# A lookup and pair-interaction kernel: ids by DMA as int16, gathers turned by VectorE, new orders

### What does this kernel compute?

```python
e = stack([tbl_f[ids[:, f]] for f in range(40)], axis=1)              # 512 x 40 x 32
z = einsum('bke,kef,bkf->bk', e[:, I], W, e[:, J])                    # 512 x 780
h = concatenate([z, dense_ctx], axis=1)                               # 512 x 796
h = maximum(h @ W_top1 + b_top1, 0)                                   # 512
h = maximum(h @ W_top2 + b_top2, 0)                                   # 256
y = h @ W_top3                                                        # 512 x 1
```

### What was edited?

- The ids of the looked-up fields come from DRAM as int16, already repeated over 128 partitions, in four loads of 512 KB; the spreading on TensorE and its conversion by ScalarE are gone. The first table is loaded from ScalarE's queue.
- All gathers read one joined table. VectorE adds each table's first row to the ids first, and a gather takes 32 samples of each of a quad's four fields. A quad is then turned by one VectorE transpose of 32x32 blocks, straight into the embeddings, in place of four TensorE transposes and a ScalarE copy.
- VectorE makes 23 one-hots and ScalarE 13 (27 and 9 before). 24 of VectorE's products are copied out of PSUM by ScalarE first (19 before), and GpSimd's five are other ones.
- TensorE runs 13 products of a constant column before its first look-up.
- A map waits for its banks half by half, and a sum waits for its two products one after the other.
- All four orders and the bank string are new.

```diff
-TENSOR_ORDER = ("iilllllilllllllllllimmtllmlslmllllllsmssmsmsmtllslmsllmlsmslmlllsmsmsmsmsmtsmmm1mssmsssmstm1mssmmmss"
-                "m1m1smssmtsmssmmsm1smssm1ms1mtsmssmmmmssm1mssmssmssms")
-VECTOR_ORDER = ("roooooorooooooooooroowwwwowoowowrwwwwwwwowwoowoowwwwwwwwwwwwwwwwwwwwwwwwwwwwwwwwwwwwwwwwwwwwwwwwwwww"
-                "wwwwawwwawwawwwwwwwwwwwwwwwwwa")
-SCALAR_ORDER = ("IIoIIoIILLIILooLooLozoocLcccLzccc1cL1zcccc11LczccccLzcccccccz")
-POOL_OPS = [82, 84, 88, 89, 92]
+TENSOR_ORDER = ("lllllllllllllllllllllllmllmlsmlmssmslmlsmsmsllmllmsmllmlsmsmsmssmsmsmsm1smssmsmsm1msmssm1m1msmsmsmss"
+                "mssmsm1mssm1msmsms1msmssmmmsmssmsmsmsms1sms")
+VECTOR_ORDER = ("rooooorooooooooroooooorowwowtowwwwwowwwwwwtwwwwwwwwwwwwwwwwtwwwwwwwwwwwwwwwtwwwwwwwwwwwwwwwwtwwwwwa"
+                "wwwwwawwwwtwawwwwwwwwwwwwwwwwwa")
+SCALAR_ORDER = "ooooLLoooLoooooozLcccczc1cc1z1cccccz1cccccczcccccccccczc"
+POOL_OPS = [77, 82, 86, 93, 95]
+WARM_UPS = 13
+WARM_BANK = 7
...
+            sp.dma_start(idx[:].rearrange("p two k a -> p (two k a)"), ids).then_inc(ids_loaded, 16)
+            load_hot_ids(0)
             sp.dma_start(vocab[:], vocab_rows).then_inc(vocab_loaded, 16)
             load_table(1)
+            load_hot_ids(1)
             load_weights(1)
...
-            pool.wait_ge(ids_loaded, 16)
-            for k, q in enumerate(GATHERED_AT):
-                for r, f in enumerate(QUAD_FIELDS[q]):
-                    for c in range(CHUNKS):
-                        nc.gpsimd.indirect_dma_start(
-                            rows[:, k, c, r, :], None, tables[f], bass.IndirectOffsetOnAxis(ap=idx[:, c, f:f + 1], axis=0)
-                        ).then_inc(gathered[k], 16)
+            pool.wait_ge(idx_ready, 1)
+            for k in range(len(GATHERED_AT)):
+                for a in range(BLOCKS):
+                    nc.gpsimd.indirect_dma_start(
+                        rows[:, k, a, :], None, table_rows_all, bass.IndirectOffsetOnAxis(ap=idx_all[:, k, a:a + 1], axis=0)
+                    ).then_inc(gathered[k], 16)
...
+            def turn(q):
+
+                k = GATHERED_AT.index(q)
+                dve.wait_ge(gathered[k], 16 * BLOCKS)
+                nc.vector.transpose(emb[:, q, :], rows[:, k].rearrange("p a d -> p (a d)")).then_inc(turned, 1)
+
+            nc.vector.memset(warm[:], 1.0).then_inc(warm_ready, 1)
+            dve.wait_ge(ids_loaded, 16)
+            nc.vector.tensor_tensor(idx_all[:], idx[:, 0], idx[:, 1], ALU.add).then_inc(idx_ready, 1)
...
                 for i in range(SLOTS):
+                    if i % 2 == 0:
+                        banks_free(("map", g), i // 2)
...
-                pe.wait_ge(weighted, by_vector(2 * b + 1))
-                if by_pool(2 * b + 1) > by_pool(2 * b - 1):
-                    pe.wait_ge(weighted_pool, by_pool(2 * b + 1))
                 for t in range(SLOTS * b, SLOTS * (b + 1)):
+                    if t % 2 == 0 and t // 2 in POOL_OPS:
+                        pe.wait_ge(weighted_pool, by_pool(t // 2))
+                    elif t % 2 == 0:
+                        pe.wait_ge(weighted, by_vector(t // 2))
...
+            pe.wait_ge(warm_ready, 1)
+            for _ in range(WARM_UPS):
+                nc.tensor.matmul(ring_ps[:, WARM_BANK, :], warm[:].to_broadcast([P, P]), warm[:].to_broadcast([P, BATCH]),
+                                 start=True, stop=True)
```

More of the change, by code:

```diff
@@ L21 @@
 BF16 = mybir.dt.bfloat16
+I32 = mybir.dt.int32
+I16 = mybir.dt.int16
 F16 = mybir.dt.float16
-I32 = mybir.dt.int32
 ALU = mybir.AluOpType
@@ L34 @@
 QUADS = FIELDS // SLOTS
+BLOCKS = BATCH // DIM
 CTX = 16
@@ L47 @@
 HOT_AT = [0, 1, 3, 5]
-HOTS = SLOTS * len(HOT_AT)
 def quads():
@@ L98 @@
 TAIL = (4, 5, 6)
[L102 to L118 removed]
+TENSOR_ORDER = ("lllllllllllllllllllllllmllmlsmlmssmslmlsmsmsllmllmsmllmlsmsmsmssmsmsmsm1smssmsmsm1msmssm1m1msmsmsmss"
+                "mssmsm1mssm1msmsms1msmssmmmsmssmsmsmsms1sms")
+BANKS = ("0172345123401256734123456123456123456123456123456123456712346701673401670134016723470156012345012301"
+         "4562301234501723560123456734123467341234671234127563401256734125612345671256345667230145672340156012"
+         "35623012356230671254021")
+VECTOR_ORDER = ("rooooorooooooooroooooorowwowtowwwwwowwwwwwtwwwwwwwwwwwwwwwwtwwwwwwwwwwwwwwwwtwwwwwwwwwwwwwwwwtwwwwwa"
+                "wwwwwawwwwwtwawwwwwwwwwwwwwwwwwa")
+SCALAR_ORDER = "ooooLLoooLoooooozLcccczc1cc1z1cccccz1cccccczcccccccccczc"
+POOL_OPS = [77, 82, 86, 93, 95]
+COPIED_OPS = [27, 31, 33, 34, 36, 43, 47, 55, 57, 59, 61, 65, 68, 73, 74, 79, 81, 85, 87, 88, 91, 96, 97, 99]
+SCALAR_ONE_HOTS = [1, 6, 11, 16, 23, 28, 29, 30, 31, 32, 33, 34, 35]
+WARM_UPS = 13
+WARM_BANK = 7
 def within(g):
@@ L149 @@
 PE_STEPS = in_order(TENSOR_ORDER, {
-    "i": [("spread", h) for h in range(len(HOT_AT))],
     "l": [("hot", step) for step in HOT_STEPS],
-    "t": [("turn", q) for q in GATHERED_AT],
     "m": [("map", g) for g in range(len(GROUPS))],
@@ L156 @@
 })
-LANDINGS = [HOT_AT[what[0]] if kind == "hot" else what for kind, what in PE_STEPS
-            if kind == "turn" or kind == "hot" and what[1] == 0]
 DVE_STEPS = in_order(VECTOR_ORDER, {
@@ L163 @@
     "a": [("save1", (part, m)) for part in range(1, len(PARTS)) for m in range(M1)],
+    "t": [("turn", q) for q in GATHERED_AT],
 })
 ACT_STEPS = in_order(SCALAR_ORDER, {
-    "I": [("ids16", (h, half)) for h in range(len(HOT_AT)) for half in range(2)],
     "o": [("one_hot", HOT_STEPS[n]) for n in SCALAR_ONE_HOTS],
-    "L": [("land", q) for q in LANDINGS],
+    "L": [("land", h) for h in range(len(HOT_AT))],
     "c": [("copy", o) for o in ALL_COPIED],
@@ L186, in bank_users @@
             continue
-        banks[step] = [digits.pop(0) for _ in range(2 * 2 if kind in ("spread", "map") else 1)]
-        before[step] = list(dict.fromkeys(last[bank] for bank in banks[step] if bank in last))
+        banks[step] = [digits.pop(0) for _ in range(2 * 2 if kind == "map" else 1)]
+        before[step] = [list(dict.fromkeys(last[bank] for bank in banks[step][i:i + 2] if bank in last))
+                        for i in range(0, len(banks[step]), 2)]
         for i, bank in enumerate(banks[step]):
@@ L197, in pair_index, with build @@
     return i * FIELDS - i * (i + 1) // 2 + j - i - 1
-def build(nc, ctx_rows, ids, hot_ids, tables, hot_tables, w_pairs, consts, vocab_rows, w1, w2, out):
+def build(nc, ctx_rows, ids, hot_ids, table_rows_all, hot_tables, w_pairs, consts, vocab_rows, w1, w2, out):
     with ExitStack() as ctx:
@@ L209, in sem @@
             return ctx.enter_context(nc.semaphore(name))
-        idx = sb("idx", [P, CHUNKS, FIELDS], I32)
-        rows = sb("rows", [P, len(GATHERED_AT), CHUNKS, SLOTS, DIM])
+        idx = sb("idx", [P, 2, len(GATHERED_AT), BLOCKS], I32)
+        idx_all = sb("idx_all", [P, len(GATHERED_AT), BLOCKS], I32)
+        rows = sb("rows", [P, len(GATHERED_AT), BLOCKS, DIM])
+        warm = sb("warm", [P, 1], BF16)
         emb = sb("emb", [P, QUADS, BATCH])
@@ L218, in build @@
         vocab = sb("vocab", [P, 4 * MAX_TILES + 1])
[L219 to L225, removed]
+        consts_sb = sb("consts_sb", [P, GROUP * DIM + M1 + M2 + M2])
+        sel = consts_sb[:, :GROUP * DIM].rearrange("p (m d) -> p m d", d=DIM)
+        b1_sb = consts_sb[:, GROUP * DIM:GROUP * DIM + M1]
+        b2_sb = consts_sb[:, GROUP * DIM + M1:GROUP * DIM + M1 + M2]
+        w3_sb = consts_sb[:, GROUP * DIM + M1 + M2:]
         y_sb = sb("y_sb", [P, P])
@@ L233, in early_sb @@
                 return early.enter_context(nc.sbuf_tensor(name, shape, dt))
-            ids_sb = early_sb("ids_sb", [HOTS, BATCH + HOTS], I32)
-            ids_rows = early_sb("ids_rows", [HOTS, BATCH + HOTS], F16)
-            ids16 = early_sb("ids16", [P, len(HOT_AT), SLOTS, BATCH], F16)
+            ids16 = early_sb("ids16", [P, len(HOT_AT), SLOTS * BATCH], I16)
+            distance = early_sb("distance", [P, SLOTS * BATCH], F16)
             one_hot = early_sb("one_hot", [P, RING_ONE_HOT, SLOTS * BATCH], BF16)
-            distance = early_sb("distance", [P, SLOTS * BATCH], F16)
             table = early_sb("table", [P, RING_TABLE, SLOTS * MAX_TILES * DIM])
@@ L257, in build @@
         gathered = [sem(f"gathered{k}") for k in range(len(GATHERED_AT))]
-        hot_ids_loaded = sem("hot_ids_loaded")
-        ids_rows_done = sem("ids_rows_done")
-        spread_done = sem("spread_done")
+        hot_ids_loaded = [sem(f"hot_ids_loaded{h}") for h in range(len(HOT_AT))]
+        idx_ready = sem("idx_ready")
+        warm_ready = sem("warm_ready")
         table_loaded = [sem(f"table_loaded{h}") for h in range(len(HOT_AT))]
-        ids16_done = sem("ids16_done")
         rest_done = sem("rest_done")
         third_done = sem("third_done")
-        distance_done = sem("distance_done")
         one_hot_by_vector = sem("one_hot_by_vector")
@@ L268, in build @@
         one_hot_used = sem("one_hot_used")
+        distance_done = sem("distance_done")
         turned = sem("turned")
```

(96 more changed lines are left out.)

3 lines of the change are left out of this document (1 added, 2 removed).

### Where does the old version spend its time?

One profiled execution on the slowest core, in us unless ns is written; L12 is line 12 of the kernel. 1 busy time (PEld: TensorE's weight loads), 2 busy tenths in 40 slices (PEclk: granted clock), 3 DMA queues, 4 the chain that ended last, 5 costly groups with the idle time before them and its releaser, 6 DMA issues.

```text
span 183.6 us, 4748 instructions
## 1 busy us (share of the span) xinstructions
PE 169.2 (92%) x2056; PEld 47.1 (26%) x2056; DVE 148.7 (81%) x140; ACT 84.9 (46%) x78; POOL 115.1 (63%) x105
## 2 busy tenths in 40 slices
PE   2799989998899988989998999989999799999993
PEld 0244422411332311222222222122222122122330
DVE  0999999998989779999888996999988996870600
ACT  4999159889299912463025420451201842100511
POOL 2777877788787778788778887778800799200000
PEclk9999999999999999999999999999999999999999
DMA  5996600001000108700000000000000000000000
GB/s 163 354 408 272 214 14 15 15 11 18 14 16 11 18 12 281 259 17 11 12 17 14 11 14 14 16 11 14 14 4 4 0 4 0 4 0 4 0 0 0
DMA packets 7052, 10.47 MB, mean 57 GB/s; under 512 B 2020, under 2 KB 4584, under 8 KB 7032
## 3 DMA queue, kind: packets, MB, share of 16 engines
q1 hardware_dynamic: 3928, 8.56, 12.8%
q0 software_dynamic: 3072, 1.58, 4.9%
q10 hardware_dynamic: 32, 0.03, 0.1%
HBM read 10.17 MB, written 0.00 MB: 55 GB/s over the span
## 4 chain that ended last, share of the span: by engine, by line
PE 75%; DVE 14%; issue 4%; ACT 2%; DMA 2%; DVEq 0%; SPq 0%; ACTq 0%
PE ring_ps L626 22%; PE ring_ps L643 20%; PE ring_ps L652 14%; PE ring_ps L590 11%; DVE prod L333 11%; PE ring_ps L693 4%; PE ring_ps L618 3%; DMA table<-hot_table 2%; DVE one_hot L502 2%; DVE rest L488 1%; PE ring_ps L603 1%; ACT ids L410 1%; ACT copied L446 1%; PE ring_ps L572 1%; ACT h L480 0%
## 5 line engine op out<-in xcount | busy, mean ns | idle before, releaser
L398 POOL DMA_INDIRECT rows<-table,idx x96 | 101.2, 1054 | 31.7 <-issue 29.0
L333 DVE TENSOR_TENSOR prod<-ring_ps,emb 128x1024 f32<-128x1024 f32 x76 | 90.1, 1218 | 12.1 <-PE ring_ps L626 9.5
L626 PE MATMUL ring_ps<-emb,wall 32*64 32x512 f32 x720 | 49.6, 611 | 4.5 <-DVE prod L333 3.5
L643 PE MATMUL ring_ps<-prod,consts_sb 128*32 128x512 f32 x400 | 50.3, 600 | 1.0 <-DVE prod L333 0.7
L446 ACT ACTIVATE copied<-ring_ps 128x1024 f32<-128x1024 f32 x24 | 24.0, 1023 | 28.2 <-PE ring_ps L626 21.6
L333 DVE TENSOR_TENSOR prod<-copied,emb 128x1024 f32<-128x1024 f32 x19 | 25.4, 1350 | 1.2 <-ACT copied L446 1.1
L652 PE MATMUL ring_ps<-zt,w_sb 128*32 128x512 f32 x224 | 26.0, 595 | 0.0
L626 PEld LDWEIGHTS ring_ps<-emb,wall 32*64 32x64 f32 x720 | 11.1, 130 | 38.9 <-DVE prod L333 17.9
L333 POOL TENSOR_TENSOR prod<-copied,emb 128x1024 f32<-128x1024 f32 x5 | 13.7, 2780 | 10.0 <-ACT copied L446 10.0
L502 DVE TENSOR_SCALAR one_hot<-ids,vocab 128x2048 bf16<-128x2048 f16 x27 | 19.2, 760 | 0.3 <-PE ring_ps L590 0.3
L422 ACT ACTIVATE distance<-ids,vocab 128x2048 f16<-128x2048 f16 x9 | 18.0, 1999 | 1.9 <-PE ring_ps L590 1.5
(11 more groups left out here) (27 smaller groups left out, 61.3 us busy)
## 6 DMA issues: line engine op xcount, KB each, us to landing
rows<-table,idx POOLq DMA_INDIRECT x96, 2.3
w_sb<-w SPq DMA_DIRECT2D x3, 512.0 KB, 4.3
table<-hot_table SPq DMA_DIRECT2D x2, 640.0 KB
table<-hot_table SPq DMA_DIRECT2D x2, 512.0 KB, 4.3
wall<-w_pairs SPq DMA_DIRECT2D x2, 512.0 KB, 9.0
wall<-w_pairs SPq DMA_DIRECT2D x2, 384.0 KB, 7.2
w_sb<-w SPq DMA_DIRECT2D x1, 768.0 KB, 6.5
wall<-w_pairs SPq DMA_DIRECT2D x1, 640.0 KB
```

What stands on the lines that cost most here:

```text
L333: return eng.tensor_tensor(prod[:, o % RING_P], products, emb[:, slots:slots + 1, :].to_broadcast([P, 2, BATCH]), ALU.mult)
L398: nc.gpsimd.indirect_dma_start(rows[:, k, c, r, :], None, tables[f], bass.IndirectOffsetOnAxis(ap=idx[:, c, f:f + 1], axis=0)).then_inc(ga ...
L626: mm = nc.tensor.matmul(pair(("map", g), i // 2)[to, i % 2, :], wall[own, g, to], emb[own, stream, :], start=True, stop=True)
L643: mm = nc.tensor.matmul(bank(("z", k))[DIM * g:DIM * (g + 1), :], sel[:, m, :], prod[:, t // 2 % RING_P, t % 2, :], start=m == 0, stop=last)
```

### What were the times without the change?

| | before |
|---|---|
| timed, median of 3 | 185.57 us |
| span of the profiled execution | 183.6 us |
| TensorE busy | 169.2 us (92%) |
| VectorE busy | 148.7 us (81%) |
| GpSimd busy | 115.1 us (63%) |
| ScalarE busy | 84.9 us (46%) |
| chain that ended last, TensorE | 75% of the span |
| chain that ended last, VectorE | 14% of the span |

### Did it help?

The edit cost 3.0% of the run time.

The changed kernel takes 191.05 us (median of four runs, 189.98 to 192.02) and the kernel before 185.53 us beside it: 1.0295 times as long, interval 1.0273 to 1.0318. It is 5.5 us slower, where 2 us faster was forecast.

What follows compares the result with a forecast made beforehand. The prediction took TensorE and VectorE, nearly full, and under them GpSimd's 96 gathers without slack as bounds. From 185.57 us it took 1.2 (quad 9 mapped earlier) and 0.9 (waiting saved behind it): 183.5 us, range 181.0 to 186.4.

Steps and rivals of the forecast that it cites:

- 1 us or so of waiting that new orders may save: Behind quad 9, ten groups, eleven sums and layers took 45.4 us before; new orders may save about 1 us of waiting.
- 0.9 us in the sum: The saving of waiting behind quad 9 by new orders, as subtracted in 185.57 - 1.2 - 0.9.
- Most of what TensorE is freed of ends as a wait for the last gather: Up to quad 9, the gathers keep number and row size, so TensorE's freed time mostly becomes waiting; total 183.5 us.
- the 1.2 us by which quad 9 was to be mapped earlier: First map of quad 9 at about 137.0 us, against 138.22 before, after a last landing near 136.0.
- hardly moves: VectorE's load over the kernel: gains six transposes of 0.6 us each, loses four one-hots of 0.76 us.
- some 0.3 us later: Start of the gathers, after one more VectorE addition; the last would land near 136.0 us.
- Half-step waits … can bring TensorE and VectorE to quad 9 earlier: Ahead of quad 9, half-step waits can bring both engines there earlier; no size of its own given.
- Warm-up products: Named with half-step waits as able to bring TensorE and VectorE to quad 9 earlier; no size of its own.
- The rival's int16 fear: Look-ups: int16 compares at about 2.4 us, not 0.76, for 23 one-hots; a third ends at 189 us; slower 0.19.
- Its other branch: VectorE stalls in its fixed order for gathers or for int16 ids crowding the early DMA; chance of slower 0.19.

### Why was the prediction wrong?

The main cause is the part that the prediction gave the least thought: the new orders, with the banks and the choice of operations that go with them. With all other parts of the change in place and the gathers started early, the kernel takes 190.26 us with the new ones and 185.28 us with the old, 5.0 us apart. Late gathers cost too, and the two losses overlap: with the gathers late in both, new and old orders are 2.9 us apart (191.05 and 188.15). So how the 5.5 us divide depends on which is undone first; undoing the late gathers alone gave 0.8 us, less than the four runs of the changed kernel lay apart (189.98 to 192.02).

- **The step that failed: "1 us or so of waiting that new orders may save", 0.9 us in the sum.** The prediction let the new orders save time behind quad 9 and put no price on them anywhere. They cost 5.0 us with early gathers and 2.9 us with late ones. Behind the start of quad 9's first product there were 45.8 us in the changed kernel (143.90 to 189.7) where there had been 44.1 (139.48 to 183.6). The other 4.4 us of the two profiled executions' difference were lost ahead of it.
- **"Most of what TensorE is freed of ends as a wait for the last gather": false, and with it the 1.2 us by which quad 9 was to be mapped earlier.** Quad 9's first product began 4.4 us later (143.90 against 139.48). The prediction took the gathers as what sets the pace. The trace of the kernel before shows no engine waiting for a gather at all. The prediction also put the last landing too late, near 135.7 us, one microsecond ahead of its use at 136.64: it added the 2.3 us from issue to landing to the end of the gather, but they count from its start. In the changed kernel a gather that ended at 117.05 us released the transpose waiting for it at 118.47, 1.4 us behind its end; by that, the last gather before (132.10 to 133.41) landed near 134.8, an estimate, 1.8 us ahead of its use. With plain loads in place of all gathers the changed kernel took 189.59 us and the one before 184.95, only 0.5 us less than with them. That a transfer lands shortly ahead of its use can come of an order built around it, and does not show that it is the bound.
- **That VectorE's load "hardly moves": right, and it did not decide.** Its busy time is 150.1 us against 148.7. A transpose took 0.71 us (0.6 estimated), and with all six left out from the kernel without gathers the time stayed (189.91 against 189.59). Over one stretch of 45.5 us VectorE had 1.1 us less to do and only waited that much longer.
- **That the gathers would start "some 0.3 us later": mis-sized.** They started 2.24 us later. The addition of 0.26 us was in the sum; what it left out was that the load of the ids (4.2 us to landing and not 2.2) shares the DMA with a 512 KB table load issued at the same moment on another queue. With the table put behind the ids on the same queue they landed after 1.9 us and the first gather started at 3.25 us. Under the new orders this gave 0.8 us (191.05 to 190.26), under the old ones 2.9 us (188.15 to 185.28): there VectorE had stood 2.5 us ahead of the first gathered quad's transpose. The last gather is late by more than the first, 4.4 us, as the chain of gathers itself grew by 2.2 us (103.4 us busy against 101.2). The Trainium skill's page "DMA: Bandwidth & Descriptors", section "Queues, rings and completion order", says that each DMA engine takes turns between the queues it has work for; by that rule, the traces agree: 4.2 us beside the table load on another queue, 1.9 us ahead of it on the same one.
- **"Half-step waits … can bring TensorE and VectorE to quad 9 earlier": right in sign.** With whole waits put back the changed kernel took 193.21 us, 2.2 us more. Warm-up products brought nothing that the trace shows, though no run leaves them out: they ended at 5.64 us, TensorE stood idle until the first look-up at 8.39, and the granted clock was at the lower level (1.2 GHz) from 7.9 to 14.7 us. Groups of four look-up products ran 0.43 us apart in that time, and in the kernel before, which has no warm-up products, they did so until 13.8 us.
- **The rival's int16 fear did not come true** (758 ns for a one-hot against 760). Its other branch, VectorE stalling in its fixed order for gathers, came in part: VectorE stood 2.24 us ahead of quad 8's transpose. With the gathers early that wait was gone, for 0.8 us in all.

What inside the orders costs the 5.0 us is settled in part. It is spread over the whole kernel: 1.4 us up to the 26th product, and 3.7 us over the rest of the products. ScalarE's 13 one-hots of 4.0 us are part of the first: halving each, in the kernel without gathers and transposes, gave 1.6 us. The chain that ended last is ScalarE's for 26% of the span under the new orders and 8% under the old, both with early gathers. For the rest the trace shows VectorE idle 15.3 us ahead of its products against 9.2, ended by maps and copies. Whether TensorE's string, the banks or the 24 copied products bring this was not tried one by one. TensorE's granted clock does not carry it: in those runs of the two kernels whose mean granted clock was 0.980 to 0.982, the new orders took 190.0 and 190.2 us, the old ones 185.1 to 186.7.

### What carries over to other kernels?

When a change brings new orders along with new mechanisms, run the new mechanisms in the old order before judging either: here the mechanisms together came out even (185.28 against 185.37 us) and the order lost five microseconds. Arrival shortly ahead of use is no proof of a bound: see whether any engine waits for the transfer, and take it away to see what is left. A short load that others wait for goes ahead of the long ones, not beside them on another queue.

### What did the runs show of the hardware?

In these traces a gather that starts while VectorE multiplies two inputs from SBUF is held until that product has ended. From the timeline of the changed kernel, gathers and products just ahead of quad 8's landing:

```profile
109.28 0.95 POOL L404 DMA_INDIRECT rows<-table_rows_all,idx_all  x1 [0.30 <-issue]
...
110.42 1.23 DVE L334 TENSOR_TENSOR prod<-copied,emb 128x1024 f32<-128x1024 f32 x1
110.53 1.94 POOL L404 DMA_INDIRECT rows<-table_rows_all,idx_all  x1 [0.30 <-issue]
...
111.56 1.22 DVE L334 TENSOR_TENSOR prod<-ring_ps,emb 128x1024 f32<-128x1024 f32 x1
...
112.71 1.23 DVE L334 TENSOR_TENSOR prod<-copied,emb 128x1024 f32<-128x1024 f32 x1
112.77 1.99 POOL L404 DMA_INDIRECT rows<-table_rows_all,idx_all  x1 [0.30 <-issue]
```

A gather takes 0.94 us, and 1.94 or 1.99 us where it starts just after a product of the "copied" kind (both inputs in SBUF) has begun. All 13 gathers over 1.0 us after 60 us of this trace, and all 10 of the kernel before, overlap such a product, and the 13 end 0.81 or 0.82 us behind its end. Gathers that overlap only products with one input in PSUM keep to 0.94 to 0.96 us there. In the first 60 us, beside VectorE's look-up work, other gathers are longer too (up to 1.84 us), which was not sorted out. The Trainium skill's page "SBUF — State Buffer", section "Who interferes with whom", says that a Vector instruction with two SBUF inputs contends with a GpSimd instruction that reads SBUF; these rows agree, as a gather takes its row numbers from SBUF.

Half a map takes as long as a whole one. The 16 records of a map took 1.11 us where both halves started together. Where the second half's weights were loaded later, the map ended 1.08 to 1.09 us behind the start of that load, in all 16 such maps after 40 us in three traces (the changed kernel, and new and old orders with early gathers); one of 1.58 us began at 89.41 us, its second half at 89.90, and it ended at 90.99. So a wait between the halves adds about its whole length to the map.
